# Dummy products, a wider key bias and a reordered last network in an eight-core decoder kernel

**Profile.** One profiled execution on the slowest core, in us unless ns is written; L12 is line 12 of the kernel. 1 busy time (PEld: TensorE's weight loads), 2 busy tenths in 40 slices (PEclk: granted clock), 3 DMA queues, 4 the chain that ended last, 5 costly groups with the idle time before them and its releaser, 6 DMA issues.

```text
span 209.9 us, 3501 instructions; the slowest of 8 cores (206.6 to 209.9 us)
## 1 busy us (share of the span) xinstructions
PE 187.2 (89%) x1288; PEld 143.4 (68%) x1288; DVE 150.7 (72%) x239; ACT 134.4 (64%) x323; POOL 108.5 (52%) x116
## 2 busy tenths in 40 slices
PE   8677996999897999999999998899889999969794
PEld 5465664897796888897887775667565678446472
DVE  3269459999989599999999647963795435683612
ACT  3383689993899999999959224254486233675040
POOL 0500049999999759999999932300233020080220
PEclk9799999999999699999999999999999999999999
DMA  5550399998340004000000000000000000000001
GB/s 165 150 140 2 74 243 324 361 335 298 92 123 2 0 0 145 9 0 3 0 0 3 0 0 0 2 3 0 0 0 5 0 3 0 0 0 0 3 0 50
DMA packets 2802, 13.30 MB, mean 63 GB/s; under 512 B 330, under 2 KB 994, under 8 KB 2530
## 3 DMA queue, kind: packets, MB, share of 16 engines
q1 hardware_dynamic: 2786, 13.09, 20.9%
HBM read 12.80 MB, written 0.29 MB: 62 GB/s over the span
## 4 chain that ended last, share of the span: by engine, by line
PE 40%; POOL 21%; DVE 15%; ACT 11%; issue 9%; DMA 2%; DVEq 0%; POOLq 0%; ACTq 0%
POOL ro_region L439 13%; POOL inject L427 6%; ACT soft_region L640 3%; PE ps L1217 3%; PE ps L997 2%; PE ps L978 2%; DVE xc_region L1450 2%; PE ps L868 2%; PE ps L1292 2%; ACT delta_region L696 2%; PE ps L1339 2%; PE ps L1079 2%; PE ps L852 2%; PE ps L864 2%; DMA x_sb<-x_dram 2%
## 5 line engine op out<-in xcount | busy, mean ns | idle before, releaser
L439 POOL TENSOR_TENSOR ro_region<-state,b_region 128x1024 f32<-128x1024 f32 x20 | 47.2, 2368 | 1.8 <-PE ps L997 1.4
L640 ACT ACTIVATE soft_region<-delta_region,a_neg 128x255 f32<-128x255 f32 x96 | 40.3, 501 | 0.8 <-DVE soft_region L1456 0.8
L1494 DVE TENSOR_TENSOR_SCAN state<-soft_region,ps 128x1024 f32<-128x1024 f32 x16 | 36.0, 2273 | 2.5 <-issue 1.5
L978 PE MATMUL ps<-head_sb,inject 128*128 128x128 f32 x256 | 34.4, 277 | 2.5 <-DVE state L1494 2.0
L997 PE MATMUL ps<-head_sb,ro_region 128*128 128x128 f32 x256 | 34.4, 279 | 0.2 <-POOL ro_region L439 0.2
L978 PEld LDWEIGHTS ps<-head_sb,inject 128*128 128x128 f32 x256 | 29.0, 142 | 7.7 <-issue 4.9
L997 PEld LDWEIGHTS ps<-head_sb,ro_region 128*128 128x128 f32 x256 | 29.3, 144 | 3.2 <-issue 1.7
L427 POOL TENSOR_SCALAR inject<-inproj_sb,bt 128x512 f32<-128x512 f32 x34 | 23.1, 691 | 0.1
L1494 DVE TENSOR_TENSOR_SCAN soft_region<-soft_region,ps 128x1024 f32<-128x1024 f32 x8 | 18.1, 2264 | 1.4 <-ACT b_region L640 1.4
L1494 DVE TENSOR_TENSOR_SCAN state<-b_region,ps 128x1024 f32<-128x1024 f32 (+1 forms) x9 | 18.3, 2038 | 0.8 <-PE ps L978 0.7
L571 ACT ACTIVATE inject<-inproj_sb,bt 128x512 f32<-128x512 f32 x28 | 18.6, 717 | 0.0
(11 more groups left out here) (280 smaller groups left out, 353.7 us busy)
## 6 DMA issues: line engine op xcount, KB each, us to landing
layers_sb<-layers_dram SPq DMA_DIRECT2D x1, 4072.0 KB, 30.1
context_sb<-context_dram SPq DMA_DIRECT2D x1, 2517.0 KB, 18.5
b_region<-c_scratch SPq DMA_DIRECT2D x2, 768.0 KB, 8.2
inproj_sb<-inproj_dram SPq DMA_DIRECT2D x2, 512.0 KB, 5.9
b_region<-c_scratch SPq DMA_DIRECT2D x2, 512.0 KB, 6.7
proj_sb<-proj_dram SPq DMA_DIRECT2D x2, 256.0 KB, 4.4
b_region<-c_scratch SPq DMA_DIRECT2D x2, 256.0 KB, 5.1
rows<-rows_dram SPq DMA_DIRECT2D x1, 512.0 KB, 29.6
```

Source lines behind the costliest of these rows:

```text
L439: pool.tensor_tensor(chunks(readout[:, step % RO, :]), chunks(state[step % HBUF]), c_rows[:, n:n + 1, :].broadcast_to([P, CH, SEQ]), ALU.m ...
L640: last = act.activation(chunks(decay[step % DBUF])[:, c, lo:hi], chunks(delta[d])[:, c, lo:hi], ACT.Exp, scale=a_neg[:, d, at:at + 1])
L978: last = pe.transpose(INJECT[step % 2][:, c * SEQ + t * P:c * SEQ + (t + 1) * P], inject[:, step % INJ, t * DIN + c * P:t * DIN + (c + 1) ...
L1494: dve.tensor_tensor_scan(state[step % HBUF][:, lo:hi][:, way], decay[step % DBUF][:, lo:hi][:, way], INJECT[step % 2][:, lo:hi][:, way], 0 ...
```

**Starting point.**

| what | value |
|---|---|
| time, median of 3 | 213.92 us (213.04 to 214.13) |
| profiled execution | 212.1 us, its slowest core's span 209.9 us |
| spans of cores 0 to 3 | 207.7, 206.6, 208.4, 208.0 us |
| spans of cores 4 to 7 | 209.6, 209.9, 208.5, 209.7 us |
| mean granted TensorE clock, cores 0 to 3 | 0.990, 0.992, 0.992, 0.983 |
| mean granted TensorE clock, cores 4 to 7 | 0.984, 0.982, 0.989, 0.975 |
| TensorE matmul, busy | 187.2 us (89%) |
| VectorE, busy | 150.7 us (72%) |
| ScalarE, busy | 134.4 us (64%) |
| GpSimd, busy | 108.5 us (52%) |

**Computes.**

```python
# layer 0: the state-space block, forwards and backwards
x, z = jnp.split(xz, 2, axis=1)
x = jax.nn.silu(_causal_conv(x, conv_w, conv_b))
x_dbl = jnp.einsum('bdl,ed->bel', x, x_proj_w)
...
dA = jnp.exp(jnp.einsum('bdl,dn->lbdn', delta, A))
dBu = jnp.einsum('bdl,bnl,bdl->lbdn', delta, Bm, x)
def step(h, inp):
    dA_l, dBu_l, C_l = inp
    h = dA_l * h + dBu_l
    return (h, jnp.einsum('bdn,bn->bd', h, C_l))
...
# layer 0: cross attention
q = x1 @ Wq + bq
k = x2 @ Wk + bk
scores = jnp.einsum('bqe,bke->bqk', q, k) * scaling
...
# layer 1: the last network
P = jnp.einsum('bsd,dr->bsr', x, U1)
H = jax.nn.gelu(jnp.einsum('bsr,rf->bsf', P, V1) + b1)
...
```

**Change tried.**

1. 26 dummy products instead of 22 before the first turn, and 3 more behind it; 12 at step 1 of the scans.
2. `qb` (step 8) writes products of 64 columns where it wrote one column; `kb` (step 24) makes its row on all 128 partitions.
3. The key bias goes into the scores as `ident` times `kb_rows`, one tile ahead of each turn instead of behind both.
4. In the last network the reciprocal root is taken on ScalarE (as in the other norms) ahead of its Gelu table load, VectorE copies both turned tiles, and both gathers come before both last products.

```diff
+            kb_rows = sb("kb_rows", [P, SEQ])
 # ScalarE
                 elif name == "kb":
-                    last = act.activation(kb_row[:, :], SPARE[0:1, 0:SEQ], ACT.Copy, scale=sc_attn0)
+                    last = act.activation(kb_rows[:, :], SPARE[:, 0:SEQ], ACT.Copy, scale=sc_attn0)
...
             heads_out(PAIRS + 1, BK[0])
+            for t in range(T):
+                inverse_root(4, t)
             act.preload_act_table(ACT.Gelu_apprx_tanh)
-            turned(4)
 # TensorE
-            keep_warm(22, BK[6])
+            keep_warm(26, BK[6])
             pe.wait_ge(s["head_in"], 16)
             for c in range(2):
                 for t in range(T):
                     pe.wait_ge(s["m_normed"], t + 1)
                     last = pe.transpose(BK[6 + c][:, t * P:(t + 1) * P], m_norm[:, t, c * P:(c + 1) * P], ident[:, :])
                 last.then_inc(s["m_turned"], 1)
+            keep_warm(3, BK[0])
             pe.wait_ge(s["in_x_in"], 16)
             pe.wait_ge(s["norm_t_saved"], 2)
...
-                            pe.matmul(SPARE[:, e:e + 1], wq0[:, c, e * P:(e + 1) * P], col("ln1_b", c), start=c == 0, stop=c == 1)
+                            pe.matmul(SPARE[:, e * DH:(e + 1) * DH], wq0[:, c, e * P:(e + 1) * P], col("ln1_b", c).broadcast_to([P, DH]), start=c == 0, stop=c == 1)
                     for hh in range(2):
-                        last = pe.matmul(SPARE[hh * QROW:(hh + 1) * QROW, 2:3], ident[:, 0:QROW], col("bkv"), start=True, stop=True)
+                        last = pe.matmul(SPARE[hh * QROW:(hh + 1) * QROW, 2 * DH:3 * DH], ident[:, 0:QROW], col("bkv").broadcast_to([P, DH]), start=True, stop=True)
...
-                    return pe.matmul(SPARE[0:1, 0:SEQ], qb[:, i:i + 1], k0_t[:, i, :], start=i == 0, stop=i == 1)
+                    return pe.matmul(SPARE[:, 0:SEQ], qb[:, i:i + 1].broadcast_to([P, P]), k0_t[:, i, :], start=i == 0, stop=i == 1)
...
             for step in range(STEPS):
+                if step == 1:
+                    keep_warm(12, CB)
                 if step + 1 < STEPS:
                     inject_step(step + 1)
...
-            turn(0)
-            for t in range(T):
-                pe.matmul(BK[t][:, 0:SEQ], ones[0:1, :], kb_row[:, :], start=True, stop=False, skip_group_check=True)
+            for t in range(T):
+                pe.matmul(BK[t][:, 0:SEQ], ident[:, :], kb_rows[:, :], start=True, stop=False, skip_group_check=True)
+                turn_tile(0, t)
...
             turn(4)
             for t in range(T):
-                tile_turned(4, t)
+                pe.wait_ge(s["turned_dve"], 4 + t + 1)
                 down(t)
             for t in range(T):
                 hidden(t)
             gathered(0)
+            gathered(1)
             up(0)
-            gathered(1)
             up(1)
 # VectorE
-                    if n == 4:
-                        dve.wait_ge(s["moments"], T * n + t + 1)
-                        dve.tensor_scalar(var[:, t:t + 1], moments[:, t, 1:2], 1.0, EPS, ALU.mult, ALU.add).then_inc(s["var"], 1)
...
-            turned(4)
+            for t in range(T):
+                dve.wait_ge(s["turned"], T * 4 + t + 1)
+                dve.tensor_copy(x_t[:, :, t * P:(t + 1) * P], BK[4 + t][:, 0:2 * P].rearrange("p (c k) -> p c k", c=2)).then_inc(s["turned_dve"], 1)
...
-            gathered(0)
+            for t in range(T):
+                gathered(t)
             dve.wait_ge(s["x_biased"], 4)
-            add(0)
-            gathered(1)
-            add(1)
+            for t in range(T):
+                add(t)
```

More of the change, by code:

```diff
@@ L241, in decoder_kernel @@
         qb = sb("qb", [P, 2])
-        kb_row = sb("kb_row", [1, SEQ])
+        kb_rows = sb("kb_rows", [P, SEQ])
         k1c = sb("k1c", [P, T, DM])
@@ L477, in _ @@
             pool.wait_ge(s["kones"], 2)
-            def inverse_root(n):
-                for t in range(T):
-                    pool.wait_ge(s["var"], T * n + t + 1)
-                    pool.tensor_tensor(rstd[:, t:t + 1], var[:, t:t + 1], half_c[:, 0:1], ALU.pow).then_inc(s["rstd"], 1)
             def add_bias(n, name):
@@ L522, in _ @@
                     pool.tensor_scalar(p_row, p_row, rinv[:, t, head:head + 1], 1.0, ALU.mult, ALU.mult).then_inc(s["p_normed_pool"], 1)
-            inverse_root(4)
             add_bias(4, "b2")
@@ L593, in spare @@
                     for e in range(2):
-                        copy(qb[:, e:e + 1], SPARE[:, e:e + 1], bias=col("bq", e))
-                    last = copy(bkv_twice[:, :], SPARE[:, 2:3])
+                        copy(qb[:, e:e + 1], SPARE[:, e * DH:e * DH + 1], bias=col("bq", e))
+                    last = copy(bkv_twice[:, :], SPARE[:, 2 * DH:2 * DH + 1])
                 elif name == "kb":
-                    last = act.activation(kb_row[:, :], SPARE[0:1, 0:SEQ], ACT.Copy, scale=sc_attn0)
+                    last = act.activation(kb_rows[:, :], SPARE[:, 0:SEQ], ACT.Copy, scale=sc_attn0)
                 elif name == "vo":
@@ L1080, in _, with turn_tile @@
                 last.then_inc(s["outproj_mm"], 1)
+            def turn_tile(n, t):
+                pe.wait_ge(s["normed"], T * n + t + 1)
+                for c in range(2):
+                    last = pe.transpose(BK[4 + t][:, c * P:(c + 1) * P], nrm[:, t, c * P:(c + 1) * P], ident[:, :])
+                last.then_inc(s["turned"], 1)
             def turn(n):
                 for t in range(T):
[L1086 to L1089, removed]
+                    turn_tile(n, t)
             def tile_turned(n, t):
```

**Effect.** The kernel now needs 2.7% less time.

The kernel after takes 207.43 us (median of 4 executions, 206.82 to 208.35) against 213.48 us before (212.23 to 214.13): ratio 0.973, 95% interval 0.967 to 0.979, a gain of 6.05 us. The forecast was 211.1 us, its range 209.4 to 213.0 us: the direction was right, and the gain was twice what was forecast. The profiled execution took 206.82 us; one before took 212.1 us.

What follows compares the result with a forecast made beforehand. It took chains of waits in four places, not engine totals, as the bound; 1.5 - 0.2 + 0.5 + 0.5 + 0.9 = 3.2 us, taken as 2.8 us since the clock may not hold everywhere: 211.1 us, range 209.4 to 213.0 us.

Steps and rivals of the forecast that it cites:

- the clock term: Input projection at the start: if the clock holds, eight products take about half their time, 1.5 us off the slowest cores.
- the key bias: Attention scores: bias products of 1.13 us, moved ahead of the copies of the turned tiles, free about 0.5 us.
- the last network: End of the kernel: root moved to ScalarE gives 0.5 us, second gather no longer waiting gives 0.9 us.
- the cost in the scans: Scans: wider spare products add some tenths of TensorE time, perhaps 0.2 us on the path.
- two shorter gaps: Around the first turn: seven more dummies shorten TensorE's idle gaps of 1.40 and 0.56 us, at no cost before data come.
- twelve dummies of step 1: Scans, before the third injection: an estimated 1.3 us of dummies in a 1.71 us gap, so nothing on the path.
- the second gather: Last network: the gather of 1.09 us no longer waits for the first tile's copy and product, 0.9 us.
- the reciprocal root: Last network: 0.68 us plus its wait on GpSimd becomes two short ScalarE instructions, 0.5 us.
- the risk named for the other side: Last network: Gelu table load behind the root delays it, part of a 215.3 us case; slower given 0.05.

Runs made afterwards that it cites:

- the path changes alone: Kernel after without the new dummies and with one-column qb products, leaving the earlier key bias and reordered last network; 211.19 us, ratio 0.988.

**Why the gain was right in direction and half in size.**

The prediction put the gain at 2.8 us, from 213.92 to 211.1 us; it was 6.05 us. Two terms, the clock and the key bias, came out at more than twice their size; the last network and the cost in the scans were within 0.4 us.

**The main cause: a shorter path on every core (2.7 to 2.9 us), and a clock that holds in the core that ends last (about 3.3 us).** The metric is the slowest of eight cores, and before the change each lost TensorE's clock at places of its own. In 20 executions of the kernel before, recorded beside the experiments, 5 of 160 core spans had a mean granted clock of 0.997 or more; they lasted 206.7 us in the mean, those with 0.99 208.1 us, those with 0.975 210.2 us and those with 0.96 212.3 us. All cores together averaged 209.4 us, but the slowest of each execution 211.5 us, 4.8 us more than a core whose clock held. After the change 27 of 32 core spans had 0.997 or more and lasted 204.0 us, and the slowest of each execution averaged 205.4 us, only 1.4 us more. So by the spans the path gave 206.7 - 204.0 = 2.7 us and the clock 4.8 - 1.4 = 3.4 us, 6.1 us together; by the stretches of the profiled executions the path gave 2.9 us.

**The step that failed: the clock term, 1.5 us.** The prediction read the fall to half clock in the input projection of one core and priced only that. What it priced came: the projection fell from 5.35 us to twice 1.99 us, and the half clock was gone on all four cores that had it. Its reason, two shorter gaps around the first turn, is not borne out: on that core the first went from 1.40 to 0.42 us and the second from 0.56 to 1.35 us, behind a transfer. But the profile before had half clock in four more places, on seven of the eight cores: at step 1 of the scans (1.1 us), at step 8 (nothing), at steps 12 and 13 (1.6 us, on the very core of the page, in whose slices the clock reads 6 of 10 there) and in the first cross attention (1.1 us). The slowest core is the one that collects most of them, so the term had to be taken from the spread of the cores, not from one stage of one; that gives 3.4 us. The twelve dummies of step 1 were judged as a cost of 1.3 us that might fit into a gap of 1.71 us; they took 1.47 us and fitted, with 0.73 us of the gap left, and what they gave was not priced.

**Which edit mends which place.** Counted over all profiled kernels: without the dummies of step 1 the clock fell there on 12 of 24 cores, with them on none of 40. With the `qb` products of one column it fell at step 8 on 18 of 32, with 64 columns on none of 32. At the projection it was low on 13 of 24 with 22 dummies ahead of the turn, and on none of 40 with 26 and the 3 behind the turn. The dummies of the three places were never varied one by one; that each group mends the place it stands at is inferred from where it stands. Three of those 13 show 1.00 in the record of the clock, but their 16 products took 6.1 to 6.3 us instead of twice 1.99 us. On these three the 22 dummies took 4.87 or 4.88 us, 0.22 us each, against 0.12 us each at step 1, so the clock had not risen when they ended. At 0.22 us each, 26 would take 5.7 us (an estimate); they took 4.4 to 5.3 us on all 40 cores, so there it had risen. Why it fell again on the other ten of the 13 this does not tell: on eight of them the dummies had ended sooner. Nothing in the change aims at steps 12 and 13: the fall came there on one core of the kernel before, on one with the dummies and wide products alone and on one with the old order of the gathers. That the profiled kernel after has none there is chance.

**That the halves are really two.** With the dummies and the wide products alone on the kernel before, the time fell by 1.0% (interval 0.5 to 1.5%), and the places they aim at were clean, but one core lost 1.1 us in the first cross attention and another 1.7 us at 67 to 71 us. With the path changes alone it fell by 1.25% (0.4 to 2.1%), and seven of eight cores fell to half clock, four of them four times. Neither alone gives the 2.7%. The two add up to 2.25%, which these intervals do not tell from 2.7%.

**The key bias: 0.5 us forecast, 1.12 us measured.** Its products, 1.13 us, were to free about 0.5 us by moving ahead of the copies of the turned rows. 0.34 us is the place (9.79 us with the products behind the turns, less the 0.5 us of the comparison, against 8.95 us); 0.28 us is the form, as a product with one row of weights between products with 128 made the weight loads pause 0.17 and 0.33 us; and 0.5 us, the part behind the start of the scores, is a meeting of two other engines that the earlier scores avoid. VectorE's comparison took 1.50 us while GpSimd added to x, and 0.54 us once it ran ahead of it; with GpSimd alone made to wait in the kernel before, it took 0.54 us as well, but the stretch gained only 0.22 us, as GpSimd's addition then met VectorE's next product (1.22 us for 0.67 us). The 0.5 us itself is thus a difference of two timelines and no run isolates it. The prediction could have seen the meeting: the timeline before showed 1.50 us beside a like instruction of 0.54 us.

The Trainium skill, page "SBUF — State Buffer", section "SBUF: two separate sides", calls the port pair that VectorE and GpSimd share an exclusive lock: when VectorE's instruction is in a 2-port mode or has two inputs in SBUF, whichever of the two engines starts first holds the pair for its whole instruction and the other blocks. The traces agree in the main: with GpSimd's addition from 129.14 to 130.69 us, VectorE's comparison, begun at 129.48 us, ended at 130.98 us, 0.29 us behind it. But with the products behind the turns the comparison is recorded 0.05 us ahead of the addition (127.76 and 127.81 us) and still took 1.60 us, so recorded starts this close do not tell who waits.

On the pauses, the Trainium skill, page "TensorEngine Tiling (Array Packing)", section "Key Properties", says that changing the tiling mode drains the engine. The 0.28 us that the full rows gave would agree with that if a product with one row of weights counts as another mode; no run here separates a drain from another cause of the pause.

**The last network: 1.4 us forecast, 1.7 us measured, the mechanism right.** The forecast took the second gather out from behind the first tile's product (0.9 us) and the reciprocal root from GpSimd to ScalarE (0.5 us). With the old order of the gathers alone the stretch took 9.86 instead of 8.71 us, 1.15 us. The root gave 0.41 us ahead of the first norm, where VectorE no longer computes the two variances in its chain (0.15 us each, and their waits), and 0.2 us behind it together with the copies. The table load, 1.28 us, was the risk named for the other side; it ended 0.29 us before the next copy needed ScalarE.

**The cost in the scans: 0.2 us forecast, none measured.** On cores that kept the clock the scans take 83.6 us with and without the dummies and wide products, and a half clock at step 8 leaves them at 83.6 us too: VectorE, GpSimd and ScalarE are the full engines there.

**What stays open.** Why one core falls at a place and another not is not explained. The path changes seem to bring a fall of their own: with them the clock fell between 182 and 190 us on 14 of 40 profiled cores (1.0 us each), without them on 1 of 24; the profiled kernel after had none, and what brings it is not shown. In the first cross attention 6 of 24 profiled cores fell with the old key bias, and none of 40 with full rows; whether it is the rows or the place that keeps the clock is open, as only 8 of the 40 had full rows behind the turns.

**What to carry to other kernels.**

When the metric is the slowest of several cores, list the granted clock of all cores over the whole span before pricing anything that keeps TensorE busy, look at the durations of like products beside it, and compare the spans of cores that held the clock with the slowest. Do it over several executions, as one profile of one execution can be lucky. Price each place by what its stretch lasts on a core with and without the fall; where other engines set the pace, as at step 8 here, half clock cost nothing. When work moves earlier, look for instructions of VectorE and GpSimd that run at the same time and take longer than their twins: the move may part them.

**What the runs showed of the hardware that was not expected.**

- Behind gaps of 0.43 and 0.28 us before the two turns, followed by products with one row of weights, the granted clock fell to 0.50 on 6 of 24 cores; with full rows on none of 40, 8 of which had the same gaps.
- Half clock at the same place of the same program comes on some cores and not on others: in the profiled execution before, at the projection on cores 4 to 7 only, at step 1 on cores 0 and 3.
- The record of the granted clock reads 1.00 from the start, while the first 22 dummies took up to 0.22 us each and later ones 0.12 us; on three cores it read 1.00 through a projection of 6.1 to 6.3 us instead of twice 1.99 us.
- A comparison on VectorE that takes 0.54 us alone took 1.50 us beside an addition of GpSimd, and 1.60 us where it began 0.05 us ahead of it.
